# The first heads of two causal attentions: what is prepared ahead of head 0 and what is made during heads 0 to 3

### Which function is being tuned?

```python
# layer 2, second half: H = 16 heads, D = 16
scores = jnp.einsum('bhtd,bhsd->bhts', Qf, Kf) * scale
scores = jnp.where(causal[None, None], scores, jnp.finfo(scores.dtype).min)
attn = jax.nn.softmax(scores, axis=-1)
out = jnp.einsum('bhts,bhsd->bhtd', attn, V)

# layer 3: 8 heads of 32, k and v shared
scores = jnp.matmul(q, jnp.swapaxes(k, -1, -2)) / jnp.sqrt(jnp.asarray(256.0, x.dtype))
scores = jnp.where(causal, scores, -jnp.inf)
w = jax.nn.softmax(scores, axis=-1)
ctx = jnp.matmul(w, v)
```

### What does the change do?

Only attentions with `cap=False` are concerned, that is a2 and a3. The prologue now turns heads 0 and 1 and makes the maxima of head 0 alone, with one dummy matmul behind a chunk in place of two, and without the two blocks of 16; the turns of head 1 lie among the chunks. The memsets of ones go ahead of everything else on VectorE. During head 0, the 12 chunks of head 1 are made and heads 2 and 3 are turned. Heads 1, 2 and 3 make 16 chunks each, by the table `CATCH_UP`, until at the end of head 3 the maxima of head 5 are done, as before. In heads 0, 1 and 2 the maxima of the next head are turned and placed after the last segment, no longer after the second. The cast of head 3 moves from before the first `place_maxima` to the start of head 0, and that of head 4 behind the second segment.

```diff
--- before.py
+++ after.py
@@ -364,6 +364,10 @@
     NC = len(chunks)
     PERG = (2 if kper else 1) * NSUB
     TB0 = 0 if kper else NSUB
+    CATCH_UP = {0: [(1, c) for c in range(NC)]}
+    CATCH_UP[1] = [(2, c) for c in range(NC)] + [(3, c) for c in range(4)]
+    CATCH_UP[2] = [(3, c) for c in range(4, NC)] + [(4, c) for c in range(8)]
+    CATCH_UP[3] = [(4, c) for c in range(8, NC)] + [(5, c) for c in range(NC)]
     S = lambda n: core.sem(f"{name}_{n}")
     q_stacked, k_stacked, pool_link = S("q_stacked"), S("k_stacked"), S("pool")
     turned, untangled = S("turned"), S("untangled")
@@ -452,6 +456,18 @@
             for u in range(U):
                 head(NH // U - 1, u, NH - U + u)
 
+
+        def chunks_at(n, slot):
+
+            if n is None or n >= U:
+                return [(None, slot)] if slot < NC and more(n, 2) else []
+            todo, extra = CATCH_UP[n], len(CATCH_UP[n]) - NC
+            a = slot + min(slot, extra // 2)
+            return todo[a:a + (2 if slot < extra // 2 else 1)]
+
+        def placed_late(n):
+
+            return n is not None and n < U - 1
 
         def late(n, k):
 
@@ -651,49 +667,47 @@
                     pe.wait_ge(k_stacked, 1)
                     for j in range(NSUB):
                         turn(Ks[:, 0], j, j)
-                        core.busy(Sp[1], 3)
-                for u in range(AHEAD):
-                    if u:
-                        core.busy(Sp[1], 16)
-                    for x in range(2):
-                        turn_part(0, u, x)
-                        core.busy(Sp[1], 3)
-                    if u == 1:
-                        turn_maxima(0, 0)
-                    for x in range(NC if u < 2 else 0):
-                        maxima(0, u, [x])
                         core.busy(Sp[1], 2)
+                for x in range(2):
+                    turn_part(0, 0, x)
+                    core.busy(Sp[1], 2)
+                for x in range(NC):
+                    maxima(0, 0, [x])
+                    core.busy(Sp[1], 1)
+                    if x in (7, NC - 1):
+                        turn_part(0, 1, x // 8)
+                turn_maxima(0, 0)
                 pe.wait_ge(ones_set, 2 if cap else KT.shape[1])
 
                 def head(i, u, n):
 
 
                     before = (i, u - 1) if u else (i - 1, U - 1)
-                    chunk = iter(range(NC))
+                    slots = iter(range(3 * NS))
 
                     def one_chunk():
 
-                        c = next(chunk, None)
-                        if kx and more(n, 2) and c is not None:
-                            maxima(*at(i, u, 2), [c])
+                        for m, c in chunks_at(n, next(slots)):
+                            maxima(*(at(i, u, 2) if m is None else at(0, 0, m)), [c])
 
                     for s in range(NS):
                         if s == 0 and late(n, 2):
                             pe.wait_ge(y_done, i * U + u - 1)
                         scores(i, u, s, one_chunk)
-                        if kx and s == 2 and more(n, AHEAD):
+                        if n != 0 and s == 2 and more(n, AHEAD):
                             turn_part(*at(i, u, AHEAD), 1)
-                        if s == 1:
-                            if kx and more(n, 1):
-                                turn_maxima(*at(i, u, 1))
-                            if more(n, AHEAD):
-                                turn_part(*at(i, u, AHEAD), 0)
+                        if s == (NS - 1 if placed_late(n) else 1) and more(n, 1):
+                            if placed_late(n) and n:
+                                pe.wait_ge(y_done, n)
+                            turn_maxima(*at(i, u, 1))
+                        if n != 0 and s == 1 and more(n, AHEAD):
+                            turn_part(*at(i, u, AHEAD), 0)
                         if s == min(3, NS - 1) and late(n, 1):
 
                             if more(n, AHEAD):
                                 pe.wait_ge(untangled, tuses(*at(i, u, AHEAD)) + PERG)
                             if kx and more(n, 1):
-                                pe.wait_ge(m_placed, i * U + u + 2)
+                                pe.wait_ge(m_placed, i * U + u + (1 if placed_late(n) else 2))
                             turn_out(*before)
                         if s == NS - 1:
                             for x in range(NS - 2):
@@ -702,8 +716,8 @@
                             for x in range(NS - 2, NS):
                                 weigh(*before, x)
                         one_chunk()
-                        if cap and s == 1 and more(n, AHEAD):
-                            turn_part(*at(i, u, AHEAD), 1)
+                        if n == 0 and s < 4:
+                            turn_part(0, 2 + s // 2, s % 2)
                 run(pe, head)
                 weigh(NH // U - 1, U - 1, NS - 2)
                 weigh(NH // U - 1, U - 1, NS - 1)
@@ -740,13 +754,15 @@
                 if not cap:
                     if not kper:
                         cast_k(copy, 0, 0, 0).then_inc(k_cast, 1)
-                    for u in range(AHEAD + 1):
+                    for u in range(AHEAD):
                         cast_head(act, copy, 0, u, u)
                 if kx:
                     place_maxima(0, 0)
 
                 def head(i, u, n):
-                    if not cap and more(n, AHEAD + 1):
+                    if n == 0:
+                        cast_head(act, copy, 0, AHEAD, AHEAD)
+                    elif more(n, AHEAD + 1):
                         cast_head(act, copy, *at(i, u, AHEAD + 1), None)
                     for s in range(NS):
                         if cap:
@@ -758,7 +774,9 @@
                                 expo(ii, uu, NS - 1)
                         else:
                             expo(i, u, s)
-                        if s == 1 and kx and more(n, 1):
+                        if n == 0 and s == 1:
+                            cast_head(act, copy, *at(i, u, AHEAD + 1), None)
+                        if s == (NS - 1 if placed_late(n) else 1) and more(n, 1):
                             place_maxima(*at(i, u, 1))
                 run(act, head)
                 if cap:
@@ -831,45 +849,51 @@
                 if cap:
                     cast_head(dve, copy, 0, 0, 0)
                     cast_head(dve, copy, 0, 1, 1)
+                for x in range(KT.shape[1]):
+                    nc.vector.memset(KT[ROWS:ROWS + 3, x, 0, :], 1.0).then_inc(ones_set, 1)
                 if not kper:
                     for j in range(NSUB):
                         untangle(KT[:, 0, j, :], j)
                 if cap:
                     nc.vector.memset(QT[ROWS:P, :, :, :], 0.0).then_inc(ones_set, 1)
                     nc.vector.memset(KT[ROWS:P, :, :, :], 0.0).then_inc(ones_set, 1)
-                for u in range(AHEAD):
-                    untangle_part(0, u, 0)
-                    untangle_part(0, u, 1)
-                    if kx and u < 2:
-                        maxima(0, u, range(NC))
-                        split_maxima(0, u)
-                    if kx and u < 2:
-                        for x in range(u * KT.shape[1] // 2, (u + 1) * KT.shape[1] // 2):
-                            nc.vector.memset(KT[ROWS:ROWS + 3, x, 0, :], 1.0).then_inc(ones_set, 1)
+                for x in range(2):
+                    untangle_part(0, 0, x)
+                maxima(0, 0, range(0, 8))
+                untangle_part(0, 1, 0)
+                maxima(0, 0, range(8, NC))
+                split_maxima(0, 0)
+                untangle_part(0, 1, 1)
 
                 def head(i, u, n):
                     before = (i, u - 1) if u else (i - 1, U - 1)
 
-                    if kx and more(n, 2):
-                        maxima(*at(i, u, 2), range(0, 5))
+                    def chunks_of(a, e):
+                        for slot in range(a, e):
+                            for m, c in chunks_at(n, slot):
+                                of = at(i, u, 2) if m is None else at(0, 0, m)
+                                maxima(*of, [c])
+                                if c == NC - 1:
+                                    split_maxima(*of)
+
+                    if n == 0:
+                        for x in range(4):
+                            chunks_of(3 * x, 3 * x + 3)
+                            untangle_part(0, 2 + x // 2, x % 2)
+                        chunks_of(12, 3 * NS)
+                        return
+                    chunks_of(0, 5)
                     if more(n, AHEAD):
                         untangle_part(*at(i, u, AHEAD), 0)
                     if late(n, 1):
                         take_out(*before)
-                    if kx and more(n, 2):
-                        maxima(*at(i, u, 2), range(5, 8))
+                    chunks_of(5, 8)
                     if more(n, AHEAD):
                         untangle_part(*at(i, u, AHEAD), 1)
-                    if kx and more(n, 2):
-                        maxima(*at(i, u, 2), range(8, 10))
```

(8 more changed lines are left out.)

### What does the profiler show before the change?

How to read it: one execution, slowest core, us unless ns; L and a number is a source line. 1 busy time by engine, 2 the same in 40 slices (tenths; PEclk the granted TensorE clock), 3 DMA queues, 4 the chain that set the end, 5 groups by cost and what they waited for, 6 DMA issues and landing times. The chain is left out here.

```text
span 4088.3 us, 84716 instructions
## 1 busy us (share of the span) xinstructions
PE 3628.5 (89%) x32526; PEld 2735.4 (67%) x32526; DVE 2350.7 (57%) x5487; ACT 1946.6 (48%) x3116; POOL 983.4 (24%) x1701
## 2 busy tenths in 40 slices
PE   5789998998979998898897999889899799888998
PEld 3468666776657766676665786567676577656776
DVE  6554586655436458665543645856544355585656
ACT  5952356344664336534566432653456642364421
POOL 4502132313210213221321021422232001242212
PEclk7999999998989999999998999999999899999999
DMA  5620000101212000100221200010021120001012
GB/s 186 238 83 32 6 2 4 52 1 55 82 40 85 24 1 2 53 3 1 71 68 48 93 6 1 2 55 1 1 94 50 42 93 6 1 2 45 2 58 95
DMA packets 59505, 182.55 MB, mean 45 GB/s; under 512 B 8534, under 2 KB 10328, under 8 KB 54520
## 3 DMA queue, kind: packets, MB, share of 16 engines
q1 hardware_dynamic: 59128, 177.43, 12.1%
HBM read 148.44 MB, written 28.97 MB: 43 GB/s over the span
## 5 line engine op out<-in xcount | busy, mean ns | idle before, releaser
L788 DVE TENSOR_REDUCE a_MX<-a_S 128x1 f32<-128x512 f32 (+2 forms) x864 | 445.5, 552 | 68.1 <-PE a_S L599 55.6
L732 ACT ACTIVATE a_P<-a_S 128x1024 f32<-128x1024 f32 (+1 forms) x360 | 333.1, 939 | 290.4 <-PE a_S L572 289.9
L1332 ACT ACTIVATE next_a_P<-next_bank 128x1024 f32<-128x1024 f32 (+1 forms) x240 | 225.3, 939 | 238.9 <-PE next_bank L1260 197.9
L595 PE MATMUL a_S<-a_KT,a_QT 96*128 96x512 bf16 (+2 forms) x864 | 284.8, 332 | 42.3 <-DVE a_MX L788 39.7
L572 PE MATMUL a_S<-a_QT,a_KT 99*128 99x128 bf16 (+6 forms) x1680 | 283.2, 276 | 3.8 <-ACT a_P L732 2.6
L2728 POOL TENSOR_TENSOR h_hl<-h_g,h_hh 128x512 fp32r<-128x512 f32 (+1 forms) x102 | 131.1, 1286 | 451.9 <-DVE h_hh L133 451.9
L1339 ACT ACTIVATE next_a_P<-next_a_P 128x1024 f32<-128x1024 f32 (+1 forms) x240 | 231.4, 966 | 0.0
L635 PE MATMUL a_O<-a_P,a_Vh 128*32 128x128 f32 (+1 forms) x5184 | 224.6, 276 | 4.4 <-POOL a_P L336 3.0
L336 POOL TENSOR_SCALAR_AFFINE_SELECT a_P<-a_P 128x128 f32<-128x128 f32 (+2 forms) x360 | 126.3, 363 | 365.2 <-ACT a_P L732 342.8
L1284 PE MATMUL next_bank<-next_a_P,next_a_Vh 128*32 128x128 f32 x3456 | 150.8, 290 | 55.6 <-ACT next_a_P L1339 39.4
L635 PEld LDWEIGHTS a_O<-a_P,a_Vh 128*32 128x32 f32 (+1 forms) x5184 | 182.0, 118 | 24.2 <-issue 11.4
(11 more groups left out here) (1155 smaller groups left out, 10389.7 us busy)
## 6 DMA issues: line engine op xcount, KB each, us to landing
h_shares<-gates SPq DMA_DIRECT2D x48, 256.0 KB, 4.4
f3uph<-cut_wup_h SPq DMA_DIRECT2D x12, 768.0 KB, 6.3
f3upl<-cut_wup_l SPq DMA_DIRECT2D x12, 768.0 KB, 7.7
f_w0f<-tern_w0f SPq DMA_DIRECT2D x6, 1024.0 KB, 6.2
f3dnh<-cut_wdn_h SPq DMA_DIRECT2D x15, 384.0 KB, 3.3
f3dnl<-cut_wdn_l SPq DMA_DIRECT2D x15, 384.0 KB, 3.9
X<-in_x SPq DMA_DIRECT2D x8, 512.0 KB, 3.6
out_tokens<-X SPq DMA_DIRECT2D x8, 512.0 KB, 2.6
```

The source lines that it names most:

```text
L595: last = nc.tensor.matmul(dst, QT[0:ROWS, u, 0, qb * P:(qb + 1) * P], KT[0:ROWS, u if kper else 0, 0, a * P:e * P], start=True, stop=(e <= ...
L732: nc.scalar.activation(Pb[(u * NS + s) % NPB][:, 0:w], src[:, 0:w], ACT.Exp, scale=50.0 if cap else scale).then_inc(exp_done, 1)
L788: nc.vector.tensor_reduce(MX[:, qb, (a // 4):(a // 4) + 1], S1[(u * NC + ci) % 2][:, 0:(e - a) * P], AX.X, ALU.max).then_inc(mx_taken, 1)
L1332: nc.scalar.activation(self.Pb[g % self.NPB][:, 0:w], self.Sp[g % 2][:, 0:w], ACT.Tanh, scale=0.25 / 50.0).then_inc(self.tanh_done, 1)
```

### How long did it take before?

| what | us |
| --- | --- |
| time before, median of 3 runs (lowest, highest) | 4088.61 (4086.57, 4095.01) |
| profiled execution, its own time | 4090.05 |
| span of its profile | 4088.3 |
| TensorE (PE) busy in the span | 3628.5 (89%) |
| VectorE (DVE) busy | 2350.7 (57%) |
| ScalarE (ACT) busy | 1946.6 (48%) |
| GpSimd (POOL) busy | 983.4 (24%) |
| mean granted TensorE clock of the profiled core | 0.969 of full |
| first a2 call: first instruction, first scores matmul of head 0 | 497.97, 532.12 |
| one copy of a turned part out of TP (DVE), a2 | 0.69 |
| one dummy block of 18 matmuls in the prologue (PE), a2 | 3.40 |
| one set of ones in KT (DVE memset), a2, four of them | 0.91 |

### What was predicted before the run?

Strict order after the prologue, then VectorE nearly full in a2 and TensorE full in a3, was taken as the bound. Net gains of 6 and 8.5 us over four calls each gave 58 us, thus 4031; predicted 4032, range 4010 to 4060.

### Faster or slower?

The kernel needs nearly the same time, 0.35% more.

| what | us |
| --- | --- |
| before, median of 10 runs (lowest, highest) | 4085.55 (4083.04, 4095.01) |
| after, median of 10 runs (lowest, highest) | 4101.56 (4094.27, 4111.39) |
| ratio after to before, 95% interval | 1.0035 (1.0025 to 1.0045) |
| span of the profiled execution after | 4095.3 |

The change made the kernel slower by 0.35%. The page after has less TensorE work (the dummy matmuls that are gone), the same VectorE work, and more waiting: behind the second bar of a line, VectorE's idle time ahead of the reductions (68.1 us before) and TensorE's ahead of the maxima matmuls (42.3 us before, the last line).

What follows compares the result with a forecast made beforehand.

Steps and rivals of the forecast that it cites:

- Head 0 starts 16.3 us earlier in a2 and 15.3 in a3: End of prologue: with head 1's maxima moved out, head 0 begins about 16.3 us earlier in a2, 15.3 in a3.
- Twelve chunks at 0.55 us and two copies are 8 us more of VectorE's work in a2: Heads of a2: 12 moved chunks cost VectorE 6.6 us, head 0's two copies of turned parts 1.4 us.
- About 1 us for the exposed split and turn, and 1 us for rougher pacing: End of head 0: split, turn and placing in a row expose about 1 us; rougher pacing adds 1 us.
- In a3 TensorE limits, and a chunk costs only its 0.3 us there: Heads of a3: twelve chunks cost 3.6 us; with 1.4, 1 and 1 the sum is 7, net 8.5 us gained.
- Range and chance of the clock: Heads 0 to 3: clock could fall to half, adding about 36 us per call, near 4320 us; little weight, slower 0.03.

### Why was the prediction wrong?

The forecast was a gain of 58 us, by 6 us in each of four calls of the 16-head attention (a2) and 8.5 us in each of four calls of the 8-head one (a3). The kernel became slower: ratio 1.0035 (1.0025 to 1.0045), 4101.6 us for 4085.6. Main cause: the maxima moved out of the prologue are paid for in full in heads 0 to 3, by VectorE's work and by new waits between VectorE and TensorE: at full clock that is 14.8 of the 16.3 us gained in an a2 call, and 13.7 of the 15.0 in an a3 call. The gaps that are left on TensorE, in a2 in the heads and in a3 at the end of the thinned prologue, cost the clock, which takes another 15 us by experiment and turns a draw into a loss.

- "Head 0 starts 16.3 us earlier in a2 and 15.3 in a3": right, 16.3 and 15.0 us by the traces. (With the forecast's own terms, 16.3 less 10 is 6.3 and 15.3 less 7 is 8.3; it took 6 and 8.5, and the sum of 58 us stays.)
- "Twelve chunks at 0.55 us and two copies are 8 us more of VectorE's work in a2": right. From head 0's start to the placing of head 5's maxima VectorE is busy 46.8 us in place of 38.3, that is 8.5 more.
- "About 1 us for the exposed split and turn, and 1 us for rougher pacing": this term failed. At full clock, as one call of the kernel with a filled prologue shows it, the same stretch of a2 grew by 14.8 us (43.6 to 58.5), not 10: beside 8.5 us of work VectorE stood idle 6.3 us more (11.7 for 5.4). I read VectorE's 88% busy share as nearly no slack, hence as a bound that would fill itself up. But two PSUM banks let TensorE run only two chunks ahead. Before, the split of the maxima ran on VectorE while TensorE weighed the values. Now TensorE waits for the split or for the chunks behind it, and then VectorE waits through the turn and the weighings: up to 3.4 us at a time at a3's head ends, and 1.7 in a2. TensorE's waits for the reduction rose from 4.1 to 11.4 us in that a2 stretch.
- "In a3 TensorE limits, and a chunk costs only its 0.3 us there": failed. At full clock that stretch grew by 13.7 us (54.5 to 68.2), not 7. TensorE's own work grew by 5.6 us, about as priced, but TensorE, with 0.2 us of idle time before, now has 8.4, of which 7.7 are waits for VectorE that the kernel before did not have. TensorE at 100% with VectorE at 73% was a balance that four more chunks a head upset.
- "Range and chance of the clock": named, as a rival with a price of 36 us a call and little weight, since TensorE would stay 85% busy. It came in a mild form. In the first calls the clock was 0.90 in that a2 stretch, with TensorE busy 79% of it, and 0.96 in a3. The same work of a2 in one and the same profile took 59.6 us at clock 1.00 and 62.8 to 64.4 at 0.91 to 0.93. With matmuls of no use put into the waits of heads 0 to 3 alone the kernel took 4087.5 us (ratio 0.9996), with the prologue filled alone 4101.1 (1.0024). So most of the clock is lost in the heads of a2, behind waits none of which is longer than 1.7 us. Not so in a3: there the clock is at its lower level for 6.9 us from the end of the prologue on, behind waits of 1.3 and 1.2 us, which makes the stretch 2.4 us longer; with the prologue filled all four a3 calls stayed at 1.00, and with the heads alone filled two of the four lost it all the same. The Trainium skill, "TensorE: Matmul & The Clock Gate", section "A second HAM failure mode: psum-queue depth-cycling", states that TensorE idling briefly but often between groups of matmuls, as banks are cycled, makes the clock go back and forth. The traces here agree: 18 waits for the reduction, 1.5 us at the longest, lie in the a2 stretch whose clock was 0.90.

The terms can be summed over the profiles. From the first VectorE instruction of a call to the placing of head 5's maxima, a2 took 77.7 us in each of its four calls before, and 81.1, 81.2, 81.1 and 77.4 after; a3 took 89.4 to 89.5 before, and 90.3 three times and 87.7 after. That is 10.9 us slower over the eight calls. At full clock a2 would take 77.7 - 16.3 + 14.8 = 76.2, and a3 the 87.7 of its last call, which was at 1.00 throughout, thus 1.5 and 1.8 us gained a call, 13 us in place of 58. The lost clock takes the other 24 us. Filling wins back only 15 of them, in part because the filled prologue itself is 1.0 us longer a call (18.8 us for 17.8 in a2) and some a2 calls still lose clock. The two profiled executions as wholes differ by 7.0 us (the spans 4088.3 and 4095.3), since the parts of the kernel that the change does not touch came out 3.9 us shorter in the second; the medians differ by 16. The profiled execution of the changed kernel was among its faster ones: 4097.3 us at a mean granted clock of 0.962, where the slowest took 4111.4 us at 0.958. The rest of the 16 us was not traced.

That it is VectorE's reductions that set the pace was tested alone: with the filling in place, and only 128 columns of each chunk reduced in heads 0 to 3, the kernel took 4036.4 us (ratio 0.9875, 0.9858 to 0.9891), 1.2% or 50 us less than the same kernel with whole reductions (ratio 0.9998), though all matmuls were left in. About 4 of these 50 us are clock that came back: three of the four a2 calls took 1.2 to 1.4 us more than the fourth with whole reductions, at 0.96 to 0.97, and none was below 1.00 with short ones.

What stays open is how much of the waiting the order of the chunks makes. Putting the extra chunks one to a place, two of them between the weighings, was expected to win 16 to 40 us and lost 16, by the ratios 1.0038 and 0.9998: 4107.8 us. One long wait of VectorE became three short ones, and the split came later before the turn that needs it; in a3 that made the stretch 2.4 us longer with the clock at 1.00 both times. Moving the weighings before the last turn was not tried. Nor was the late placing tried without the moved chunks.

The prologue's dummy matmuls, taken over both layers, were not a reserve to draw on either. Thinned in the kernel before, with nothing else changed, they gave 4088.3 us (ratio 0.9995), but as the sum of two opposite effects: in a2 the clock between the first two placings fell to 0.83 and they lay 18.2 us apart for 17.0; in a3 head 0 began 3.7 us earlier, and up to the placing of head 5's maxima a call was 2.1 to 3.7 us shorter, though three of four lost clock at the start of head 0. By these rows, thinning a3 alone would win some 10 us, as an estimate; it was not tried.

### What carries over to other kernels?

Where two engines hand work to each other through two buffers, a busy share of 88% is no promise that moved work fills the rest: price it at its full time on the slower engine, and add what each engine waits for at the points where the other does something long. Before moving work out of a prologue whose gaps are filled with dummy matmuls, ask which waits TensorE will have, where the work goes and in the thinned prologue itself. Here waits of 0.3 to 1.7 us were enough, so count the lower clock for a part of such a stretch, as a term of the sum and not as a remote rival. TensorE's busy share alone did not tell it: the a2 stretch was at 0.90 with TensorE busy 79% of it, and at 1.00 with 77% in one call of the kernel with the prologue filled.

### What did the runs show of the hardware that was not expected?

- The clock fell to its lower level in stretches whose single TensorE waits were 0.3 to 1.6 us: at the end of head 1 of a2 it was 0.50, and 42 weighing matmuls took 2.62 us, where 48 took 1.53 before. With twenty matmuls of no use a call, in such waits of four heads, the kernel took 16 us less (by the ratios 1.0035 and 0.9996).
- The same kernel, the same call and the same work got different clocks within one execution: 0.91, 0.91, 1.00 and 0.93 in the four a2 calls of one profile, for 63.9, 64.4, 59.6 and 62.8 us. A difference of 5 us between two such calls says nothing of their schedules unless the clock is read beside it.
